# Gaussians of two pairs at a time, an earlier load, and the first filter behind two chunks of the second

### Which function is being tuned?

```python
# B = 64 graphs, N = 128 nodes, NF = 128 features, NG = 64 Gaussians, all float32
h = relu(layernorm(x))                       # x: (64, 128, 128)
# adj: (64, 128, 128) is both the distances e and the factor A
offsets = linspace(0, 5, 64); coeff = -0.5 / (offsets[1] - offsets[0]) ** 2
g  = exp(coeff * (e[:, :, :, None] - offsets) ** 2)      # (b, i, j, 64)
hf = softplus(g @ W1.T + b1) - ln2                       # first filter,  (b, i, j, 128)
Wf = hf @ W2.T + b2                                      # second filter, (b, i, j, 128)
rf = h @ Wa.T                                            # (b, j, 128)
y  = sum_j rf[j] * Wf[i, j] * A[i, j] ** 2
y  = softplus(y @ Wd1.T + bd1) - ln2
out = x + y @ Wd2.T + bd2
```

### What does the change do?

Three things. First, ScalarE computes squares and Gaussians for two pairs with one instruction each (128 x 2048 instead of 128 x 1024): the Gaussians ahead of ln in even pairs, the squares ahead of ln in odd ones. The Gaussian buffer holds four pairs, the softplus buffer two, the ring of distances eight, and four more pairs of distances are loaded at the start. Second, x and the matrix of batch 1 are loaded at the start, ahead of the store of the squares, no longer behind the first four loads of squared adjacency. Third, TensorE places the first filter (and the slot) behind chunks 0 and 1 of the second filter, not behind 0, 1 and 2. The rest of the diff carries the new buffer and ring indices through.

```diff
--- before.py
+++ after.py
@@ -14,6 +14,7 @@
 PAIRS = TILES // 2
 CHUNKS = 4
 RING = 4
+D_RING = 8
 R_RING = 4
 CUTOFF = 5.0
 
@@ -102,11 +103,11 @@
         out_sb = sb("out_sb", [P, F])
 
 
-        dist_wide = sb("dist_wide", [P, RING, 2, HALF])
+        dist_wide = sb("dist_wide", [P, D_RING, 2, HALF])
         sq_wide = sb("sq_wide", [P, RING, 2, 2, HALF])
         sq = sb("sq", [P, 2, 2, HALF])
-        gauss = sb("gauss", [P, 2, 2, HALF])
-        soft = sb("soft", [P, CHUNKS * HALF])
+        gauss = sb("gauss", [P, 4, 2, HALF])
+        soft = sb("soft", [P, 2, CHUNKS * HALF])
         h = sb("h", [P, 2, CHUNKS, HALF])
         factor = sb("factor", [P, R_RING, 2, HALF])
         product = sb("product", [P, CHUNKS, HALF])
@@ -170,9 +171,13 @@
         def slots_before(b):
             return FIRST_SLOTS + SLOTS * b
 
-        def loads_of(b, p, copies):
-
-            return 16 * copies * ((PAIRS // RING) * b + p // RING + 1)
+        def loads_of(b, p, copies, ring):
+
+            return 16 * copies * ((PAIRS // ring) * b + p // ring + 1)
+
+        def by_two(b, p):
+
+            return (PAIRS // 2) * b + p // 2 + 2
 
         block = ctx.enter_context(nc.Block())
 
@@ -225,14 +230,13 @@
             load(0, 0)
             sp.dma_start(weights_sb[:, :], weights).then_inc(weights_in, 16)
             load_dist(0, 1)
+            load(1, 1)
             store_squares(0)
             load_dist(0, 2)
             load_dist(0, 3)
             sp.wait_ge(squares_stored, STORES)
             for p in range(RING):
                 load_squares(0, p)
-            sp.wait_ge(batch_in[0], LOADS)
-            load(1, 1)
 
             def store(b, count):
                 sp.wait_ge(slot_done, count)
@@ -389,14 +393,14 @@
                                         product[:, c, :].rearrange("p (r j) -> p r j", r=GROUPS), AX,
                                         ALU.add).then_inc(summed, 1)
 
-            def clamp(g):
+            def clamp(g, buf):
                 dve.wait_ge(exp_done, g + 1)
-                nc.vector.tensor_scalar(soft[:, :], soft[:, :], EXP_CEILING, None, ALU.min).then_inc(clamp_done, 1)
+                nc.vector.tensor_scalar(soft[:, buf, :], soft[:, buf, :], EXP_CEILING, None, ALU.min).then_inc(clamp_done, 1)
 
             def softplus(g, buf):
                 dve.wait_ge(ln_done, g + 1)
                 nc.vector.scalar_tensor_tensor(out=h[:, buf, :, :].rearrange("p c e -> p (c e)"), in0=z_all,
-                                               scalar=b1_shift[:, 0:1], in1=soft[:, :],
+                                               scalar=b1_shift[:, 0:1], in1=soft[:, buf, :],
                                                op0=ALU.add, op1=ALU.max).then_inc(h_done, 1)
                 dve.wait_ge(h_done, g + 1)
                 dve.sem_inc(z_taken, 1)
@@ -490,25 +494,36 @@
 
                 t = 2 * (p % 2)
                 for u in range(2):
-                    act.dma_start(dist_wide[u * M:(u + 1) * M, p % RING, :, :],
-                                  distances[b, p // 2, u, t:t + 2, :].partition_broadcast(M)).then_inc(dist_in[p % RING], 16)
-
-            def square(b, p, used):
-                if used is not None:
-                    act.wait_ge(gauss_done, used)
-                act.wait_ge(dist_in[p % RING], loads_of(b, p, 2))
-                nc.scalar.activation(sq[:, p % 2, :, :], dist_wide[:, p % RING, :, :], ACT.Square,
+                    act.dma_start(dist_wide[u * M:(u + 1) * M, p % D_RING, :, :],
+                                  distances[b, p // 2, u, t:t + 2, :].partition_broadcast(M)).then_inc(dist_in[p % D_RING], 16)
+
+            def first_square(p):
+                act.wait_ge(dist_in[p], loads_of(0, p, 2, D_RING))
+                nc.scalar.activation(sq[:, p, :, :], dist_wide[:, p, :, :], ACT.Square,
                                      bias=offs_col[:, 0:1]).then_inc(sq_done, 1)
 
-            def gaussians(b, p):
-                act.wait_ge(sq_done, PAIRS * b + p + 1)
-                nc.scalar.activation(gauss[:, p % 2, :, :], sq[:, p % 2, :, :], ACT.Exp, scale=COEFF).then_inc(gauss_done, 1)
-
-            def exp_z(g, safe_z, read):
+            def first_gaussians(p):
+                act.wait_ge(sq_done, p + 1)
+                nc.scalar.activation(gauss[:, p, :, :], sq[:, p, :, :], ACT.Exp, scale=COEFF).then_inc(gauss_done, 1)
+
+            def squares_of_two(b, p):
+
+                d = p % D_RING
+                act.wait_ge(gauss_done, by_two(b, p) - 1)
+                act.wait_ge(dist_in[d], loads_of(b, p, 2, D_RING))
+                act.wait_ge(dist_in[d + 1], loads_of(b, p + 1, 2, D_RING))
+                nc.scalar.activation(sq[:, :, :, :], dist_wide[:, d:d + 2, :, :], ACT.Square,
+                                     bias=offs_col[:, 0:1]).then_inc(sq_done, 1)
+
+            def gaussians_of_two(b, p):
+                act.wait_ge(sq_done, by_two(b, p))
+                nc.scalar.activation(gauss[:, p % 4:p % 4 + 2, :, :], sq[:, :, :, :], ACT.Exp,
+                                     scale=COEFF).then_inc(gauss_done, 1)
+
+            def exp_z(g, buf, safe_z):
+
                 act.wait_ge(z_ready, 2 * g + 2)
-                if read is not None:
-                    act.wait_ge(h_done, read)
-                nc.scalar.activation(soft[:, :], z_all, ACT.Exp,
+                nc.scalar.activation(soft[:, buf, :], z_all, ACT.Exp,
                                      bias=b1_col[:, 0:1]).then_inc(z_taken if safe_z else exp_done, 1)
 
             def ln_z(g, buf, safe_z):
@@ -516,11 +531,12 @@
                 act.wait_ge(filt_ready, FILT_CREDIT - CHUNKS + CHUNKS * g)
                 if safe_z:
                     act.wait_ge(z_taken, g + 1)
-                    nc.scalar.activation(h[:, buf, :, :].rearrange("p c e -> p (c e)"), soft[:, :], ACT.Ln, bias=0.5,
+                    nc.scalar.activation(h[:, buf, :, :].rearrange("p c e -> p (c e)"), soft[:, buf, :], ACT.Ln, bias=0.5,
                                          scale=0.5).then_inc(h_done, 1)
                 else:
                     act.wait_ge(clamp_done, g + 1)
-                    nc.scalar.activation(soft[:, :], soft[:, :], ACT.Ln, bias=0.5, scale=0.5).then_inc(ln_done, 1)
+                    nc.scalar.activation(soft[:, buf, :], soft[:, buf, :], ACT.Ln, bias=0.5,
+                                         scale=0.5).then_inc(ln_done, 1)
 
             def exp_hidden(count):
                 act.wait_ge(slot_done, count)
@@ -530,57 +546,66 @@
                 act.wait_ge(soft_d_exp, turn)
                 nc.scalar.activation(hd[:, :], soft_d[:, :], ACT.Ln, bias=0.5, scale=0.5).then_inc(hd_done, 1)
 
-            def batch(b, last, safe_z):
+            def batch(b, left, safe_z):
+
                 for p in range(PAIRS):
                     g = b * PAIRS + p
-                    more = not last or p + 2 < PAIRS
-                    over = (p + 2) // PAIRS
-                    if more:
-                        square(b + over, (p + 2) % PAIRS, g + 1)
+
+                    def follows(ahead):
+                        return left is None or ahead < PAIRS + left
+
+
+                    if p % 2 == 0 and follows(p + 2):
+                        gaussians_of_two(b + (p + 2) // PAIRS, (p + 2) % PAIRS)
+                    if p % 2 == 1 and follows(p + 3):
+                        squares_of_two(b + (p + 3) // PAIRS, (p + 3) % PAIRS)
                     ln_z(g, p % 2, safe_z)
-                    ahead = p + 6
-                    if not last or ahead < PAIRS:
-                        act.wait_ge(sq_done, g + 3)
-                        load_dist(b + ahead // PAIRS, ahead % PAIRS)
-                    if more:
-                        gaussians(b + over, (p + 2) % PAIRS)
+                    if follows(p + 10):
+
+                        act.wait_ge(sq_done, by_two(b, p + 2))
+                        load_dist(b + (p + 10) // PAIRS, (p + 10) % PAIRS)
                     if p == STEP_EXP:
                         exp_hidden(slots_before(b) + 1)
                     if p == STEP_LN:
                         ln_hidden(b + 1)
-                    if not last or p + 1 < PAIRS:
-                        exp_z(g + 1, safe_z, g + 1)
+                    if follows(p + 1):
+                        exp_z(g + 1, (p + 1) % 2, safe_z)
 
             nc.scalar.preload_act_table_set("natural_log_exp_and_others")
             act.wait_ge(cleared, 4)
             act.wait_ge(weights_in, WEIGHTS)
             for p in range(2):
-                square(0, p, None)
-                gaussians(0, p)
+                first_square(p)
+                first_gaussians(p)
                 act.wait_ge(sq_done, p + 1)
                 load_dist(0, p + RING)
+            for p in range(RING + 2, D_RING + 2):
+                load_dist(p // PAIRS, p % PAIRS)
+            squares_of_two(0, 2)
             act.wait_ge(flag_set, 1)
             safe = act.value_load(z_safe[0:1, 0:1], min_val=0, max_val=1)
```

(58 more changed lines are left out.)

### Where does the old version spend its time?

One profiled execution on the slowest core, in us unless ns is written; L12 is line 12 of the kernel. 1 busy time (PEld: TensorE's weight loads), 2 busy tenths in 40 slices (PEclk: granted clock), 3 DMA queues, 4 the chain that ended last, 5 costly groups with the idle time before them and its releaser, 6 DMA issues.

```text
span 2961.8 us, 47381 instructions
## 1 busy us (share of the span) xinstructions
PE 2922.9 (99%) x8777; PEld 1186.1 (40%) x8777; DVE 2705.4 (91%) x4624; ACT 2916.7 (98%) x2179; POOL 2533.4 (86%) x1348
## 2 busy tenths in 40 slices
PE   6999999999999999999999999999999999999998
PEld 2444444444444444444444444444444444444443
DVE  4999999999999999999999999999999999999998
ACT  6999999999999999999999999999999999999997
POOL 4888888888888888888898888888888888888886
PEclk8999999999999999999999999999999999999999
DMA  8999999999999999999999999999999999999995
GB/s 233 274 276 277 290 294 293 281 281 269 292 272 288 281 277 298 281 268 285 284 292 283 282 283 285 282 278 285 280 281 282 284 289 281 277 287 278 283 279 153
DMA packets 192676, 822.95 MB, mean 278 GB/s; under 512 B 28689, under 2 KB 61457, under 8 KB 127121
## 3 DMA queue, kind: packets, MB, share of 16 engines
q1 hardware_dynamic: 111376, 556.35, 61.6%
q10 hardware_dynamic: 81280, 266.40, 35.7%
HBM read 814.25 MB, written 8.39 MB: 278 GB/s over the span
## 4 chain that ended last, share of the span: by engine, by line
PE 98%; DMA 1%; DVE 0%; SPq 0%; issue 0%; DVEq 0%; ACT 0%; POOL 0%
PE filt_ps L587 62%; PE z_ps L583 33%; DMA adj_sb<-distances 1%; PE z_ps L602 1%; PE z_ps L594 1%; PE z_ps L598 1%; PE z_ps L603 0%; PE z_ps L591 0%; DVE product L380 0%; SPq L200 0%; DMA squares<-adj_sq 0%; DVE yt L388 0%; SPq L203 0%; SPq L190 0%; SPq L182 0%
## 5 line engine op out<-in xcount | busy, mean ns | idle before, releaser
L285 POOL TENSOR_TENSOR factor<-sq_wide,rft 128x1024 f32<-128x1024 f32 x1024 | 2414.2, 2362 | 393.1 <-DVE product L380 269.3
L587 PE MATMUL filt_ps<-h,weights_sb 128*128 128x512 f32 x4096 | 1898.4, 606 | 16.9 <-DVE product L380 16.2
L380 DVE SCALAR_TENSOR_TENSOR product<-filt_ps,b_col,factor 128x512 f32<-128x512 f32 x2048 | 1518.9, 744 | 141.1 <-PE filt_ps L587 135.1
L388 DVE TENSOR_REDUCE yt<-product 128x4 f32<-128x512 f32 x2048 | 1386.3, 680 | 0.5 <-DVE product L380 0.5
L587 PEld LDWEIGHTS filt_ps<-h,weights_sb 128*128 128x128 f32 x4096 | 736.9, 190 | 1143.4 <-issue 971.0
L511 ACT ACTIVATE soft<-z_ps,weights_sb 128x2048 f32<-128x2048 f32 x512 | 1044.3, 2040 | 20.4 <-PE z_ps L583 20.2
L583 PE MATMUL z_ps<-gauss,weights_sb 64*128 64x512 f32 x4096 | 1026.9, 618 | 1.9 <-ACT soft L511 1.9
L519 ACT ACTIVATE h<-soft 128x2048 f32<-128x2048 f32 x512 | 1019.0, 1990 | 0.2
L500 ACT ACTIVATE sq<-dist_wide,weights_sb 128x1024 f32<-128x1024 f32 x512 | 629.3, 1229 | 8.7 <-DMA weights_sb<-weights 7.5
L583 PEld LDWEIGHTS z_ps<-gauss,weights_sb 64*128 64x128 f32 x4096 | 369.2, 186 | 540.1 <-issue 511.5
L505 ACT ACTIVATE gauss<-sq 128x1024 f32<-128x1024 f32 x512 | 580.4, 1134 | 0.1
(11 more groups left out here) (42 smaller groups left out, 279.0 us busy)
## 6 DMA issues: line engine op xcount, KB each, us to landing
sq_wide<-squares SPq DMA_DIRECT2D x512, 1024.0 KB, 13.2
dist_wide<-distances ACTq DMA_DIRECT2D x1016, 256.0 KB, 8.5
squares<-adj_sq SPq DMA_DIRECT2D x512, 8.0 KB
x_sb<-x_t SPq DMA_DIRECT2D x64, 64.0 KB, 7.8
adj_sb<-distances SPq DMA_DIRECT2D x64, 64.0 KB, 13.9
out_t<-out_sb SPq DMA_DIRECT2D x64, 64.0 KB, 13.5
dist_wide<-distances SPq DMA_DIRECT2D x8, 256.0 KB, 5.7
weights_sb<-weights SPq DMA_DIRECT2D x1, 545.5 KB, 6.2
```

What stands on the lines that cost most here:

```text
L285: nc.gpsimd.tensor_tensor(factor[:, n % R_RING, :, :].rearrange("p u (c j) -> p u c j", c=GROUPS), sq_wide[:, p % RING, :, n % 2, :].rearr ...
L380: nc.vector.scalar_tensor_tensor(out=product[:, c, :], in0=filt_ps[:, c, :], scalar=b2_col[:, 0:1], in1=factor[:, n % R_RING, c % 2, :], o ...
L388: nc.vector.tensor_reduce(yt[:, odd, first:first + (GROUPS - 1) * ROWS + 1:ROWS], product[:, c, :].rearrange("p (r j) -> p r j", r=GROUPS) ...
L587: return nc.tensor.matmul(filt_ps[:, c, :], w2_sb[:, :], h[:, buf, c, :], start=True, stop=True)
```

### How fast was the old version?

| | |
|---|---|
| median of 3 runs | 2968.03 us |
| profiled execution | 2963.63 us, span 2961.8 us, granted TensorE clock 0.995 |
| busy: PE, ACT, DVE, POOL | 2922.9, 2916.7, 2705.4, 2533.4 us |
| second filter (PE, line 587) | 1898.4 us busy |
| first filter (PE, line 583) | 1026.9 us busy |
| ACT: exp of z, ln, square, Gaussian | 1044.3, 1019.0, 629.3, 580.4 us |
| their mean length | 2040, 1990, 1229, 1134 ns |
| DVE product, reduction | 1518.9, 1386.3 us; one 744, 680 ns |
| chain that ended last | PE 98%, DMA 1% |
| DMA | 822.95 MB, 278 GB/s over the span |
| PE busy in 0:50, 50:100 us | 20.63, 50.00 us |
| third read of the first slot (DVE, line 345) | starts 1512.19, takes 0.28 us: ends 1512.47 |

### Did it help?

The kernel now needs 2.5% more time.

The kernel got slower: 3045.34 us median of 4 runs (3042.42 to 3046.40) against 2969.1 us of the kernel before on the same chip, ratio 1.0249 with a 95% interval of 1.0221 to 1.0277. The forecast was 3018 us, 2975 to 3040.

A forecast was written before the change was run, and what follows sets the result against it. The prediction took TensorE to set the steady pace, with the chain of waits 98% TensorE. It summed 2968 + 70 (slot waits) - 13 (early load), rounded down for partial overlap to 3018 us, range 2975 to 3040.

The forecast's parts named there:

- The mechanism: At the slot, the first filter's fourth chunk waits for VectorE's reads behind chunk 0, now third: about 1.1 us a batch.
- the slots' waits: TensorE's first filter at both slots loses 1.1 us a batch, times 63 about 70 us.
- TensorE sets the pace and the merged activations move nothing: Steady part: chain of waits 98% TensorE; merged activations free ScalarE (2916.7 us busy) and hardly move the end.
- The wait added at the first slot: First filter's fourth chunk, due near 4.8, slot reads ending near 5.7: TensorE loses about 0.9 us more.
- The wait added at the second slot: By the same sum as at the first slot, TensorE loses 0.25 us at the second.
- The early load, 13 us won: At the start, batch 1's x and matrix land before the first factors; four more pairs' distance loads compete: 13 us won.
- Rounded down for partial overlap: Whole kernel: the sum 2968 + 70 - 13 was lowered to 3018 us for partial overlap.
- The rival I named: Steady part: ScalarE sets the pace; fewer activations win about 1 us a batch, early load leaves about 2950 us; faster 0.16.

### Why was the prediction wrong in size and right in direction?

The forecast was about 50 us slower, 3018 us; the kernel became 76 us slower, 2969.1 to 3045.34 us. The main cause is the moved first filter, through VectorE's program order. That move made alone in the old kernel took the time from 2966.57 to 3055.73 us; undone in the changed kernel it brought the time back to 2963.06. The path is this. The small products of a slot lie in the bank of the first filter's fourth chunk; VectorE reads them behind its product of chunk 0. TensorE makes four chunks of the second filter in a burst of 3.63 us, VectorE takes one every 1.25 us. With chunk 0 second in the burst VectorE was free for the slot 3.69 us after the burst's start and waited 0.31 us, until 4.00; with chunk 0 third it comes at 4.94 us, and TensorE waits for it: the first filter at the slots takes 2.95 and 2.30 us instead of 2.02 and 1.92, a batch 46.8 instead of 45.5 us. That it is VectorE's order and not TensorE's was shown by moving only VectorE's reads ahead of chunk 0, with TensorE's order kept: 2984.19 us, and first filters of 2.30 and 1.92 us. The Trainium skill's page "PSUM — Partial Sum Buffer" (Engine vs sequencer instructions) says that TensorE's matmuls start and complete in program order while the other three engines' queues are strict FIFO. The trace agrees: VectorE reads the slot at 1546.78, behind chunk 0's product at 1545.53, though the slot's products, by their modelled ends, had been there since about 1545.8.

The mechanism was right; the sum failed by its sizes. It came to 50 us, and the two profiled executions are 80.7 us apart. Of the 30.7 us that were missed, 10 are the slots' waits in 62 batches (put at 70, measured 80), 8.2 lie behind the last first slot and were not in the sum, 7 were taken off for overlap, and 5.3 are the start (put at 13 won, 7.7 left). Point by point:

- **TensorE sets the pace and the merged activations move nothing: right.** With the placement put back, the steady batch of the kernel with merged activations is 45.5 us as before, though ScalarE's busy time in the page falls from 2916.7 to 2871.8 us.
- **The wait added at the first slot, put at 0.9 us: right.** 2.95 - 2.02 = 0.93 us.
- **The wait added at the second slot, put at 0.25 us: too small.** 2.30 - 1.92 = 0.38 us; VectorE is done with the reads 5.43 us after the burst's start. Both slots together were put at 1.1 us a batch and 70 us in all; measured are 1.31 us in the chain and about 80 us over 62 batches. This is the largest mis-sized term.
- **The early load, 13 us won: the mechanism is right, the net is smaller.** The first slot came 12.2 us earlier, but the second batch took 51.3 us where 46.8 is its pace, as the loads of squared adjacency were late (in that stretch one wait of GpSimd for them was 7.97 us), so 7.7 us stay. The load alone, in the old kernel, gave 14 us (2966.57 to 2952.59), with its first slot 4.8 us earlier still, at 38.3 us. I had counted the four more pairs of distances as competition in DMA. What I had not seen was ScalarE's program order: it issues those loads, and does the merged square, ahead of the first exp of z, which starts at 23.26 us instead of 14.80. How much each of the two costs was not separated. The three kernels that share this start reach their first slot at 42.8, 43.1 and 45.8 us in one profile each, so a single such difference is good to a few microseconds only.
- **"Rounded down for partial overlap": wrong.** The plain sum was 3025 us; there was no overlap to be had, since TensorE stood on the chain for 97% of the span. A wait added to it moved the end in full.
- **The end was not in the sum.** Behind the last first slot the changed kernel takes 93.1 us, the old 84.9. Some 2.4 us of the difference are slots again, and 1.4 lie behind the last first filter, where VectorE has one chunk more to work off. The rest begins with this gap, in the timeline of the changed kernel, VectorE:

```profile
2966.25 0.74 DVE L384 SCALAR_TENSOR_TENSOR product<-filt_ps,b_col,factor 128x512 f32<-128x512 f32 x1
2970.04 0.69 DVE L392 TENSOR_REDUCE yt<-product 128x4 f32<-128x512 f32 x1 [3.05 <-issue]
```

VectorE stands for 3.05 us with nothing to wait for that the profile shows, and TensorE's burst behind it takes 5.33 us instead of 3.63. Such a gap, 3.05 to 4.98 us long, is in the profile of the changed kernel and of three others (placement put back, placement alone, VectorE's reads moved), and not in that of the kernel before or of the early load alone; one profile each can't say whether it is there in every run. During the gap one packet of an instruction queue moved; but the kernel before moved one between 2886 and 2891 us too, at nearly the same place in its last batches, and VectorE had no gap over 0.50 us from 2876 to 2895. The Trainium skill's page "Runtime: NRT & Kernel Launch" (Instruction fetch mechanics) says that an engine's instructions are streamed in blocks by its own DMA queue and that a taken branch out of the window forces a fetch. The trace does not bear out a branch: VectorE's first product behind its loop starts at 2939.07, 28 us and five pairs ahead of the gap, and the gap stands in straight code. Whether a late block of instructions is the cause was not tried and stays open.

The rival I named, that ScalarE sets the pace behind TensorE's full look and fewer activations would pay for the slot's waits, fell with the same 45.5 us a steady batch, with and without the merging.

### What carries over to other kernels?

When an instruction is moved on one engine, ask which step of the other engine's fixed program order releases it, and count that engine's place, not the data's. Here a 0.31 us wait of VectorE in the old kernel was the whole slack at the first slot; shifting one 1.25 us chunk ahead of the reads turned the wait around and cost 0.93 us there, and 1.31 us a batch with the second slot. If the row of the engine that sets the pace shows no idle time, look for groups whose busy time grows at the same count and nearly the same mean. And neither an operation that is merged for a steady gain nor the issuing of later loads should stand ahead of a start that needs neither.

### What was unexpected?

- Taking 45 us of busy time off ScalarE (2916.7 to 2871.8) left the steady batch within 0.1 us, although both engines read as full in the kernel before (TensorE 2922.9, ScalarE 2916.7 of 2961.8 us). The chain of waits (98% TensorE) pointed the right way; the unchanged batch decided it. It was close: from 1000 to 1400 us ScalarE was busy 400.0 of 400 us before and 393.9 with the activations merged, and in the kernel with the early load alone the chain runs mostly over ScalarE from 2859.8 to 2922.6 us.
- TensorE's weight loads show a gap of 0.76 us instead of 0.24 where the first filter (64 rows) and the second (128 rows) follow each other directly, before and after the change. So moving the first filter within the burst, at the same number of changes, saves nothing there. Both gaps, in the changed kernel:

```profile
1541.77 0.30 PEld L612 LDWEIGHTS filt_ps<-h,weights_sb 128*128 128x128 f32 x2 [0.76 <-issue]
...
1542.31 0.19 PEld L612 LDWEIGHTS filt_ps<-h,weights_sb 128*128 128x128 f32 x1 [0.24 <-issue]
```

Behind the small 128-row products of a slot the first filter's weight load shows no such gap (1545.73). The Trainium skill's page "TensorEngine Tiling (Array Packing)" (Key Properties) says that changing the tiling mode drains TensorE. The gap at the direct changes fits with that, but no run here shows that a drain is its cause.
